# Two attention layers on one core: the first layer's widened reciprocal sums move into another buffer, with a step of two elements

## What was changed

The buffer `rwide` goes. The buffer `prod`, which holds partial products while the first layer's statistics are gathered and is not used after that, is widened from 96 to 128 partitions, and the widened sums are written into it. In the first layer they take every second element of 1024; in the second layer they are 512 elements side by side. TensorE reads them as they lie.

```diff
-        prod = sb("prod", [3 * BW, 2, CH])
+        prod_sb = sb("prod", [P, 2, CH])
+        prod = prod_sb[0:3 * BW]
...
-        rwide = sb("rwide", [P, JT, MT * P])
+        rwide0 = prod_sb[:, 0].rearrange("p (t d s) -> p t d s", t=JT, s=2)[:, :, :, 0]
+        rwide1 = prod_sb[:, 0, 0:JT * MT * P].rearrange("p (t d) -> p t d", t=JT)
...
-            def turn_sums(S, r, bank):
+            def turn_sums(S, r, bank, wide):
...
-                                                   rwide[:, t, m * P:(m + 1) * P], ident_sb[:])
+                                                   wide[:, t, m * P:(m + 1) * P], ident_sb[:])
...
-                        turn_sums(S0, r - 1, 2)
+                        turn_sums(S0, r - 1, 2, rwide0)
...
-                        turn_sums(S1, r - 1, 2)
+                        turn_sums(S1, r - 1, 2, rwide1)
...
-            def invert_sums(S, r, nh, par):
+            def invert_sums(S, r, nh, par, wide):
...
-                v.tensor_copy(rwide[:].rearrange("p t (h e) -> p t h e", h=nh),
+                v.tensor_copy(wide.rearrange("p t (h e) -> p t h e", h=nh),
...
-                        invert_sums(S0, r - 1, NH0, par)
+                        invert_sums(S0, r - 1, NH0, par, rwide0)
...
-                        invert_sums(S1, r - 1, NH1, par)
+                        invert_sums(S1, r - 1, NH1, par, rwide1)
```

## The computation

```python
# layer 0: 256 rows i, 4 heads of 64; layer 1: 128 rows, 8 heads of 32
scores = einsum('bhcij,bhcik->bhijk', q, k) * scale + bias
a = softmax(scores, axis=-1)
o = g * einsum('bhijk,bhcik->bhcij', a, v)      # g = sigmoid(projection)
x = x + einsum('oc,bcij->boij', wrep_w, o) + wrep_b
# layer 1: the same form with a bias of its own, and Wo, bo
```

## The kernel as it stood

| | |
|---|---|
| median of 3 runs | 4871.13 us (4865.41 to 4873.25) |
| the profiled execution | span 4874.6 us |
| TensorE matmul busy | 4590.1 us (94%) |
| VectorE busy | 3974.1 us (82%) |
| ScalarE busy | 3814.8 us (78%) |
| GpSimd busy | 2183.1 us (45%) |
| chain that ended last | PE 85%, DVE 8%, of that `rwide` at line 919 4% |
| `rwide` copy, line 919 | x384, busy 301.9 us, mean 786 ns |
| copy of `v_sb` out of PSUM, line 939, 128x512 f32, from 1000 to 2000 us | x100, mean 692 ns |

### Its profile

One profiled execution on the slowest core, in us unless ns is written; L12 is line 12 of the kernel. 1 busy time (PEld: TensorE's weight loads), 2 busy tenths in 40 slices (PEclk: granted clock), 3 DMA queues, 4 the chain that ended last, 5 costly groups with the idle time before them and its releaser, 6 DMA issues.

```text
span 4874.6 us, 136268 instructions
## 1 busy us (share of the span) xinstructions
PE 4590.1 (94%) x40196; PEld 3608.2 (74%) x40196; DVE 3974.1 (82%) x12015; ACT 3814.8 (78%) x11656; POOL 2183.1 (45%) x1950
## 2 busy tenths in 40 slices
PE   4549999999999999999999998999999999999999
PEld 0007777777777777777777776888888888888887
DVE  6767888878887888878887886888888888888888
ACT  3437888888888888888888886888888888888887
POOL 3005555555555555555555543333333333333333
PEclk7769999999999999999999999999999999999999
DMA  9874444554454445554444443444434444344443
GB/s 332 323 272 126 129 131 132 133 135 131 131 132 129 130 131 132 133 135 130 132 132 129 130 118 82 106 106 105 108 104 106 106 106 108 104 106 106 106 107 92
DMA packets 492432, 648.94 MB, mean 133 GB/s; under 512 B 82672, under 2 KB 319600, under 8 KB 492400
## 3 DMA queue, kind: packets, MB, share of 16 engines
q1 hardware_dynamic: 492400, 648.55, 48.2%
HBM read 242.42 MB, written 70.25 MB: 64 GB/s over the span
## 4 chain that ended last, share of the span: by engine, by line
PE 85%; DVE 8%; DMA 3%; SPq 2%; issue 2%; ACT 1%; POOL 0%; DVEq 0%; POOLq 0%; ACTq 0%
PE ps L560 16%; PE ps L576 13%; PE ps L599 11%; PE ps L654 10%; PE ps L539 8%; PE ps L550 5%; PE ps L636 5%; PE ps L585 4%; DVE rwide L919 4%; PE ps L630 3%; PE ps L702 3%; PE ps L690 3%; DVE ps L911 2%; DMA p_sb<-in_ln_b_dram 1%; PE ps L507 1%
## 5 line engine op out<-in xcount | busy, mean ns | idle before, releaser
L742 ACT ACTIVATE p_sb<-ps,nmax 128x256 f32<-128x256 f32 x4096 | 1915.7, 476 | 499.2 <-DVE nmax L911 486.3
L911 DVE CUSTOM_DVE_ANT_0 ps<-ps,nbias 128x256 f32<-128x256 f32 x4096 | 1661.6, 447 | 420.2 <-PE ps L550 225.0
L560 PE MATMUL ps<-ident_sb,p_sb 128*128 128x128 f32 x8192 | 1230.0, 273 | 0.3 <-ACT p_sb L742 0.3
L748 ACT ACTIVATE pT_sb<-ps 128x512 f32<-128x512 f32 x1664 | 1004.0, 603 | 122.7 <-PE ps L560 118.4
L560 PEld LDWEIGHTS ps<-ident_sb,p_sb 128*128 128x128 f32 x8192 | 960.0, 141 | 24.6 <-ACT p_sb L742 0.9
L742 ACT ACTIVATION_READ_ACCUMULATOR p_sb<-ps,nmax 128x1 f32 x4096 | 834.6, 204 | 0.0
L576 PE MATMUL ps<-pT_sb,v_sb 128*64 128x256 f32 (+1 forms) x8192 | 829.1, 388 | 0.0
L944 DVE SCALAR_TENSOR_TENSOR qk_sb<-ps,qk_sb 128x512 f16<-128x512 f32 x768 | 528.6, 688 | 201.9 <-ACT qk_sb L766 196.0
L539 PE MATMUL ps<-stacked 128*128 128x256 f16 x4096 | 615.9, 273 | 4.1 <-DMA stacked<-qk_sb 2.8
L422 POOL TENSOR_TENSOR sqr<-x 128x512 f32<-128x512 f32 x128 | 133.0, 1039 | 1067.9 <-DVE x L976 1067.9
L911 DVE DVE_READ_ACCUMULATOR2_ANT nmax<- 128x1 f32 x4096 | 579.4, 141 | 0.0
(11 more groups left out here) (129 smaller groups left out, 8096.7 us busy)
## 6 DMA issues: line engine op xcount, KB each, us to landing
stacked<-qk_sb SPq DMA_DIRECT2D x3072, 64.0 KB, 2.0
stacked<-qk_sb SPq DMA_DIRECT2D x1024, 128.0 KB, 2.3
x_in<-in_x_dram SPq DMA_DIRECT2D x128, 256.0 KB, 3.1
w_in<-in_ln_w_dram SPq DMA_DIRECT2D x128, 256.0 KB, 3.4
b_in<-in_ln_b_dram SPq DMA_DIRECT2D x128, 256.0 KB, 3.6
x_dram<-x SPq DMA_DIRECT2D x128, 256.0 KB, 2.3
ya<-x_dram SPq DMA_DIRECT2D x128, 256.0 KB, 2.7
out_dram<-sq SPq DMA_DIRECT2D x128, 256.0 KB, 2.2
```

What stands on the lines that cost most here:

```text
L560: last = nc.tensor.transpose(psT[h % 2][:, u, t * P:(t + 1) * P], p_sb[:, h % 4, t, u * P:(u + 1) * P], ident_sb[:])
L742: nc.scalar.activation(p_sb[:, h % 4, t, :], psS[h % 2][:, t, :], ACT.Exp, bias=nmax[:, par, 2 * h + t:2 * h + t + 1], scale=-1.0, accum_o ...
L748: nc.scalar.activation(pT_sb[:, h], psT[h % 2], ACT.Copy).then_inc(S["pt"], 1)
L911: last = v.tensor_tensor_reduce(psS[h % 2][:, t, :], psS[h % 2][:, t, :], nbias[:, h, t, :], 1.0, BIG, ALU.add, ALU.min, nmax[:, par, 2 * ...
```

## Timing with the edit

Run time stayed within half a per cent, up by 0.48%.

The change makes the kernel slower by half a per cent: median 4895.01 us (4890.18 to 4896.83, 4 runs) against 4872.19 us (4865.41 to 4879.6, 4 runs), ratio 1.0048 with a 95% interval of 1.0033 to 1.0062. The profiled execution spans 4895.0 us and TensorE's mean granted clock in it is 0.977 of full speed, as before.

A forecast was written before the change was run, and what follows sets the result against it. The prediction took TensorE to set the first layer's pace, with 85% of the chain of waits. Removing its 0.49 us wait for the copy in 128 rows, other costs zero, gave 4871 - 63 = 4808 us, range 4798 to 4905.

The forecast's parts named there:

- A spaced destination makes the copy run at one element per step: First layer's reciprocal copy on VectorE: spaced writing was to slow it to the form of the 692 ns copy out of PSUM.
- It then no longer stands behind GpSimd: First layer's copy was to end before the matmuls, removing TensorE's 0.49 us wait in 128 rows: 63 us less.
- The 0.26 us more of VectorE time in the other rows: Slower copy in the other 128 first-layer rows, claimed to fit within 0.67 us of slack and counted as zero.
- TensorE's spaced reads: zero: TensorE reading the spaced sums: only 128 elements stand spaced in each matmul of 273 ns, so counted as zero.
- The rival for the slower side: Copy keeps fast form and GpSimd wait; spaced writes cost TensorE up to 0.37 us in 128 rows: 4918 us; slower 0.32.

## Review

### Why the prediction was wrong

The forecast was 63 us less, 4808 us; the outcome is 22.8 us more, 4895 us. The main cause: TensorE's weight loads of the widened sums slow from 140 to 209 ns when their elements lie two apart, which costs 0.09 us on the mean in each of the first layer's 256 rows, while the copy, whose wait for GpSimd was to go, keeps that wait. With the step in TensorE's reading alone the kernel took 4895.0 us; with the same new buffer and no step at all it took 4871.95 us, beside 4873.37 us for the kernel before. Why a spaced load is slower, the runs don't show. That the outcome lies in the stated range of 4798 to 4905 us is luck: the range's slow side stood for a dearer write, and the loss came from the read.

- **"A spaced destination makes the copy run at one element per step": wrong, and the step on which the sum hung.** The copy takes 427 to 1503 ns after the change, 426 to 1512 ns before it, and it still ends 0.28 us after the GpSimd addition it started beside. Writing and reading with a step of four did not end the fast form (the copy's 0.43 us) either: 0.65 us with GpSimd quiet, shorter than the 0.69 us forecast for one element per step, and 1.69 us with it busy, so it still stands behind GpSimd. The Trainium skill ("VectorE: DVE Perf Modes", What auto-detection actually checks) names no step among the conditions of the two-port form, the fast form here, for 32-bit elements; by that rule the copy stays as it was, and the trace agrees, with its 427 ns. The prediction gave this too little weight: no row of the profile spoke for the opposite, since the copy of 692 ns that it was compared with differs in where it reads from, PSUM, and not in its spacing.

- **"It then no longer stands behind GpSimd", worth 63 us: right in mechanism and size, for an instruction that really leaves the fast form.** With the first layer's copy in the old buffer replaced by an instruction that has a second operand in PSUM, the sums were spread in 686 ns in every row, with GpSimd busy or not. TensorE's wait of 0.49 us in 128 rows went, nothing gave it back, and the kernel took 4809.92 us, 63 us less than the 4873.37 us of the kernel before. The 0.26 us more of VectorE time in the other rows cost nothing, as forecast. The Trainium skill ("SBUF — State Buffer", Who interferes with whom) says that a VectorE instruction with at most one input in SBUF and outside the two-port forms doesn't contend with GpSimd; the 686 ns beside a running addition agree.

- **"TensorE's spaced reads: zero": wrong.** The argument looked at the 273 ns of a matmul, and the turning matmul's median only went to 283 ns. But it is the weight load, which stands in a group of its own in the profile, that grows by 69 ns, so the sums go in there. Apart from its wait for the copy TensorE is idle for less than 1 us of the first layer's 2537 us in the kernel before, so what the loads hold up isn't made good elsewhere: from the first of a row's turning matmuls to the next score matmul 0.59 us pass in place of 0.49 in a row where GpSimd is quiet, and 0.56 in place of 0.46 in one where it is busy.

- **The rival for the slower side, a spaced write that costs up to 0.37 us (4918 us): half right.** It kept the wait for GpSimd, as happened, but put the loss on the write. At a step of two the write costs next to nothing (429 against 427 ns at the median, and the kernel took 4895 us with it as with the spaced reading alone). Of the two steps tried, only four makes the write dearer, by 0.22 us; there the kernel took 4924.13 us.

### What to carry to other kernels

A VectorE copy of float32 between two places in SBUF was not taken off its fast form, nor out of GpSimd's way, by a step of two or four elements in its destination; an operand in PSUM did it (0.69 us in every row, GpSimd busy or not), and where such a copy stands behind GpSimd on the critical path the slower but undisturbed form can be the faster one. Before spacing a tile, look at who reads it: if TensorE loads it as weights, look at the weight-load group of the profile and not only at the matmuls. A forecast that rests on an engine choosing another form of an instruction needs a row in which just the changed property differs.

### What the runs showed of the hardware that was not expected

- On the mean a weight load of 128x128 float32 took 140 ns with the elements side by side and 209 ns at a step of two; at a step of four it took the same 209 ns.
- The fast copy of 512 float32 elements per partition wrote at a step of two in the time that it takes side by side (0.43 us), and at a step of four in 0.65 us.
- A VectorE instruction with an operand in PSUM, of 0.69 us, ran entirely inside a GpSimd addition of 1.27 us, where the copy that takes 0.43 us alone took about 1.5 us. A plain copy out of PSUM did the same: 238 of them started inside GpSimd instructions, and none took over 692 ns.
